# Implied waits left out, the last edge table's sums and the lo halves of W moved from GpSimd to VectorE, and every engine's steps in another order

**Profiler page.** The page is one execution under the profiler, slowest core; times in us unless marked ns, Lnnn a source line. Parts: engine busy times, 40 slices in busy tenths (PEclk is TensorE's granted clock), DMA queues, the critical chain, the costliest instruction groups (busy, mean ns, idle before and its releaser), DMA issues.

```text
span 116.0 us, 1990 instructions; the slowest of 8 cores (114.9 to 116.0 us)
## 1 busy us (share of the span) xinstructions
PE 106.4 (92%) x691; PEld 100.6 (87%) x691; DVE 85.3 (74%) x190; ACT 58.0 (50%) x107; POOL 24.4 (21%) x45
## 2 busy tenths in 40 slices
PE   4999888699989999999599999999999999999980
PEld 4987476599779999998399999999999999999970
DVE  5248989999899999999996959998959425024031
ACT  5231798866979999457276057293525032000000
POOL 6001399001000049999510000000000000000000
PEclk9999999976999999999999999999999999999999
DMA  3597879999800000550000000760007600002714
GB/s 85 103 281 160 213 237 320 321 310 311 232 17 0 0 6 0 157 205 0 0 6 0 0 0 0 196 174 0 0 0 201 167 0 0 0 0 107 199 55 181
DMA packets 5352, 12.30 MB, mean 106 GB/s; under 512 B 576, under 2 KB 2624, under 8 KB 5344
## 3 DMA queue, kind: packets, MB, share of 16 engines
q1 hardware_dynamic: 5344, 12.19, 36.3%
HBM read 10.09 MB, written 2.10 MB: 105 GB/s over the span
## 4 chain that ended last, share of the span: by engine, by line
PE 65%; DVE 18%; issue 8%; ACT 6%; POOL 0%; ACTq 0%; DVEq 0%; POOLq 0%
PE f1B L1329 11%; PE f2B L1329 9%; PE f0B L1329 8%; PE yB L1300 5%; PE yB L1131 3%; PE qrB L1272 3%; PE tB L1313 3%; PE f2B L1232 2%; PE qrB L1264 2%; DVE RR L901 2%; DVE TT L844 2%; ACT mid L567 2%; PE h0B L1300 2%; PE h1B L1198 2%; DVE WT L865 2%
## 5 line engine op out<-in xcount | busy, mean ns | idle before, releaser
L1329 PE MATMUL f1B<-WT,YT 128*128 128x384 f32 x96 | 18.4, 340 | 0.0
L1329 PE MATMUL f2B<-WT,YT 128*128 128x384 f32 x96 | 18.3, 338 | 0.0
L1329 PEld LDWEIGHTS f1B<-WT,YT 128*128 128x128 f32 x96 | 16.5, 188 | 0.1
L1329 PEld LDWEIGHTS f2B<-WT,YT 128*128 128x128 f32 x96 | 16.5, 188 | 0.0
L1329 PE MATMUL f0B<-WT,YT 128*128 128x292 f32 x96 | 14.2, 299 | 0.0
L1329 PEld LDWEIGHTS f0B<-WT,YT 128*128 128x128 f32 x96 | 13.3, 188 | 0.1
L417 POOL TENSOR_TENSOR WT<-stage,WT 128x768 fp32r<-128x768 f32 x4 | 10.1, 2525 | 15.8 <-ACT WT L586 15.8
L1300 PE MATMUL yB<-G,RR 128*128 128x256 f32 x72 | 9.5, 281 | 0.0
L411 POOL COPY Y<-y_fix 128x2 f32<-128x2 f32 x8 | 2.4, 309 | 31.5 <-PE tB L1313 25.7
L1300 PEld LDWEIGHTS yB<-G,RR 128*128 128x128 f32 x72 | 9.0, 189 | 0.0
L909 DVE SCALAR_TENSOR_TENSOR Y<-yB,d_all,mid 128x510 f32<-128x510 f32 x8 | 5.9, 744 | 4.1 <-PE yB L1300 4.1
(11 more groups left out here) (181 smaller groups left out, 218.8 us busy)
## 6 DMA issues: line engine op xcount, KB each, us to landing
rows<-x SPq DMA_DIRECT2D x4, 512.0 KB, 5.8
X<-x_pairs SPq DMA_DIRECT2D x3, 512.0 KB, 6.8
rows<-ffn_w SPq DMA_DIRECT2D x2, 768.0 KB, 13.6
stage<-ffn_w SPq DMA_DIRECT2D x2, 768.0 KB, 11.0
out<-rows SPq DMA_DIRECT2D x3, 512.0 KB, 4.4
stage<-ffn_w SPq DMA_DIRECT2D x2, 584.0 KB, 10.6
X<-x_first SPq DMA_DIRECT2D x2, 256.0 KB, 5.4
stage<-lora_b SPq DMA_DIRECT2D x1, 384.0 KB, 4.4
```

Source lines behind the costliest of these rows:

```text
L1329: mm = pe.matmul(fB[r][:, 0:n], YT[:, j % 2, w, c, :], WT[:, m, c, n0:n0 + n], start=(k == 0), stop=(k == FP - 1))
```

**Starting point.**

| what | value |
|---|---|
| median of 3 runs | 118.44 us (117.9 to 118.68) |
| the profiled execution | 118.36 us, span of its slowest core 116.0 us (the cores: 114.9 to 116.0 us) |
| TensorE matmuls busy | 106.4 us, 92% |
| VectorE busy | 85.3 us, 74% (190 instructions) |
| ScalarE busy | 58.0 us, 50% (107 instructions) |
| GpSimd busy | 24.4 us, 21% (45 instructions) |
| chain that ended last | TensorE 65%, VectorE 18%, issue 8%, ScalarE 6% |

**Computes.**

```python
# x (64, 64, 1024), style cond_512 (64, 128); each core has 8 of the 64
out = x
for i, typ in enumerate(('same', 'upsample', 'same', 'downsample')):
    s = style @ mod_w[i].T + mod_b[i]
    weight = SCALE * weights[i] * s[:, None, :, None]
    weight = weight * rsqrt(sum(weight * weight, (2, 3)) + EPS)[:, :, None, None]
    ...                                 # conv of that type, bias, blur
logits = out @ gate_w.T + expert_bias   # 4 experts
top1 = argmax(logits)
z = einsum('nh,erh->ner', out, lora_A); d = einsum('ner,ehr->neh', z, lora_B)
return x + out @ W_up.T + d[top1]
```

**Modification.**

1. Waits are left out that another wait of the same engine or of a step before it implies (for example those for `dve_zeros`, `pool_zeros` and `b0_ready` after their first use).
2. GpSimd no longer makes the sums of the last edge table. VectorE makes them in three instructions (five before), the last one a multiply and add.
3. GpSimd no longer makes the lo halves of W's third region. VectorE makes all of them.
4. The lists of steps of ScalarE, VectorE and TensorE are in another order. Their steps are otherwise the same.

The diff, cut; each order is shown up to the third region of the first product with W and its route:

```diff
@@ GpSimd
-            def y_tap_sums():
...
-                for n in range(2):
-                    pool.wait_ge(y_tap_sum, n + 1)
-                    nc.gpsimd.tensor_tensor(y_sum[:, 0, :, :], y_sum[:, 0, :, :], y_sum[:, 1, :, :], ALU.add).then_inc(y_tap_sum, 1)
...
-            def ffn_lo(r, c0):
-
-                pool.wait_ge(wt_hi[r], c0 // (CH // 2) + 1)
-                nc.gpsimd.tensor_tensor(ffn_part(LO, r, c0, c0 + 2), ffn_raw(r, c0, c0 + 2),
-                                        ffn_part(HI, r, c0, c0 + 2).bitcast(F32), ALU.subtract).then_inc(wt_lo[r], 1)
...
-            y_tap_sums()
             y_table()
             y_columns(0, 0)
             y_columns(0, 1)
-            ffn_lo(2, 0)
             y_columns(1, 0)
-            ffn_lo(2, 2)
             y_columns(1, 1)
-            ffn_lo(2, 4)
-            ffn_lo(2, 6)
             lora_lo()
@@ VectorE
+            def y_tap_sums():
+
+                dve.wait_ge(l_w3, 32)
+                nc.vector.tensor_tensor(y_sum[:, 0, :, :], taps[:, 1, 3:10:2, :], taps[:, 1, 0:7:2, :], ALU.add)
+                nc.vector.tensor_tensor(y_sum[:, 1, :, :], taps[:, 1, 2:9:2, :], taps[:, 1, 1:8:2, :], ALU.add).then_inc(y_tap_sum, 1)
+
+            def y_taps():
+                dve.wait_ge(y_tap_sum, 1)
+                nc.vector.scalar_tensor_tensor(flat(y_sum[:, 0, :, :]), flat(y_sum[:, 1, :, :]), BLUR[1] / BLUR[0], flat(y_sum[:, 0, :, :]),
+                                               ALU.mult, ALU.add).then_inc(y_taps_ready, 1)
...
             def h_join_sum(i, a):
 
                 dve.wait_ge(h_psum, upto(i, a))
-                dve.wait_ge(h_mid, three_upto(i, a))
-                dve.wait_ge(pool_zeros, 2)
-                if i > 1:
-                    dve.wait_ge(h_lo, split_upto(i - 1, a))
...
@@ VectorE, the order
...
             demod_roots()
-            scale_e2()
             scale_e3()
-            edge_biases()
+            y_tap_sums()
+            y_taps()
+            scale_b0()
+            scale_e1()
             r_tap_sums()
...
+            split_x(1, 0)
+            h_differences(0, 0)
+            edge_u_scale()
+            qr_table_lo()
+            edge_u_bias()
             scale_t(1, 0)
...
             edge_u_outermost()
-            qr_table_lo()
+            scale_t(1, 1)
             r_odd_from_psum(0, 0)
             r_odd_from_psum(0, 1)
-            scale_t(1, 1)
...
             split_x(2, 0)
...
+            route(0)
+            ffn_lo(2, 0)
+            ffn_lo(2, 2)
+            ffn_lo(2, 4)
+            split_x(2, 1)
+            yt_out(1, 0)
+            y_from_psum(1, 1)
...
+            ffn_lo(2, 6)
...
@@ TensorE, the order
...
             edge_u()
             make_r0()
+            conv_h(1, 0)
             edge_v()
-            conv_h(1, 0)
             make_q(1)
             edge_y()
-            conv_h(1, 1)
+            conv_y0(0)
             make_r(1)
...
-            turn_y(1, 0)
+            conv_y(1, 1)
+            make_r(2)
+            conv_h_sum(2, 0)
+            ffn(0, 2, 0, 6)
+            ffn(0, 2, 6, 12)
+            ffn(0, 2, 12, 18)
+            conv_h_sum(2, 1)
+            turn_z(0)
             conv_h_parts(2, 0)
-            conv_y(1, 1)
-            ffn(0, 2, 0, 6)
             make_q(3)
-            ffn(0, 2, 6, 12)
-            turn_z(0)
...
```

More of the change, by code:

```diff
@@ L481, in t_scale0 @@
             def t_scale0(a):
-                act.wait_ge(t_taps_ready, 1)
-                act.wait_ge(e3_ready, 1)
+                if a == 0:
+                    act.wait_ge(t_taps_ready, 1)
+                    act.wait_ge(e3_ready, 1)
                 nc.scalar.activation(t0(a), flat(t_const[:]), ACT.Copy, scale=col(E3, 0, a)).then_inc(t0_ready, 1)
             def q_scale0(a):
-                act.wait_ge(e2_ready, 1)
-                act.wait_ge(q_psum, 1)
+                if a == 0:
+                    act.wait_ge(e2_ready, 1)
+                    act.wait_ge(q_psum, 1)
                 nc.scalar.activation(q0(a), qrB[:, 4 * C * a:4 * C * (a + 1)], ACT.Copy, scale=col(E2, 0, a)).then_inc(q0_ready, 1)
             def split_x(i, a):
-                act.wait_ge(x_landed[i % 2], 16 * ((i + 1) // 2))
-                act.wait_ge(dve_zeros, 1)
-                act.wait_ge(s0_ready, 1)
+                if a == 0:
+                    act.wait_ge(x_landed[i % 2], 16 * ((i + 1) // 2))
+                if upto(i, a) == 3:
+                    act.wait_ge(dve_zeros, 1)
+                    act.wait_ge(s0_ready, 1)
                 if i > 1:
@@ L509, in h_from_psum @@
             def h_from_psum(i, a):
-                act.wait_ge(b0_ready, 1)
-                act.wait_ge(pool_zeros, 2)
+                if upto(i, a) == 1:
+                    act.wait_ge(b0_ready, 1)
+                    act.wait_ge(pool_zeros, 2)
                 act.wait_ge(h_psum, upto(i, a))
@@ L540, in h_split @@
                 act.wait_ge(h_diff, upto(i, a))
-                act.wait_ge(y_psum, upto(i - 1, a))
+                if i == 1:
+                    act.wait_ge(y_psum, upto(0, a))
                 nc.scalar.activation(G[:, a, HI, :, 0:N + 1], h_planes(i, a), ACT.Copy).then_inc(h_hi, 1)
@@ L561, in y_from_psum @@
             def y_from_psum(i, a):
-                act.wait_ge(edges_ready, 1)
+                if upto(i, a) == 1:
+                    act.wait_ge(edges_ready, 1)
                 act.wait_ge(y_x2, upto(i, a))
-                if i or a:
-                    act.wait_ge(y_out, upto(i, a) - 1)
                 nc.scalar.activation(mid[:, 0:S].rearrange("p (f m) -> p f m", f=2),
@@ L573, in yt_out @@
                 act.wait_ge(yt_psum, upto(i, a))
-                if i >= 2:
+                if i >= 2 and a == 0:
                     act.wait_ge(f_psum, 3 * i - 3)
@@ L590, in lora_hi @@
                 nc.scalar.activation(BT[:], lb_raw, ACT.Copy).then_inc(bt_hi, 1)
+            h_table_hi()
             h_table0(0)
-            h_table_hi()
+            h_table0(1)
             square_weights()
-            h_table0(1)
             root()
@@ L600, in _ @@
             h_from_psum(0, 0)
-            scale_t(1, 0)
[L602 to L607, removed]
+            split_x(1, 0)
+            q_scale0(0)
+            h_columns(0, 0)
+            q_scale0(1)
+            qr_table_hi()
+            scale_t(1, 0)
+            scale_t(1, 1)
             split_x(1, 1)
             r_from_psum(0, 0)
-            scale_t(1, 1)
             r_from_psum(0, 1)
             ffn_hi(0, 0)
+            h_from_psum(0, 1)
+            q_split(1, 0)
             ffn_hi(0, 1)
-            q_split(1, 0)
             q_split(1, 1)
@@ L617, in _ @@
             scale_t(2, 0)
-            h_from_psum(1, 1)
+            h_columns(0, 1)
+            h_columns(1, 0)
+            y_from_psum(0, 0)
             scale_t(2, 1)
             ffn_hi(1, 0)
-            h_columns(0, 1)
+            yt_out(0, 0)
             r_from_psum(1, 0)
-            h_columns(1, 0)
-            y_from_psum(0, 0)
+            y_from_psum(0, 1)
+            h_split(1, 0)
             r_from_psum(1, 1)
             r_split(1, 0)
+            h_from_psum(1, 1)
+            yt_out(0, 1)
@@ L627, in _ @@
+            scale_t(3, 0)
+            ffn_hi(1, 1)
             q_split(2, 0)
-            scale_t(3, 0)
             q_split(2, 1)
[L630 to L636, removed]
             h_columns(1, 1)
             y_from_psum(1, 0)
-            ffn_hi(2, 0)
+            scale_t(3, 1)
             h_split(1, 1)
             r_split(1, 1)
+            split_x(2, 0)
@@ L642, in _ @@
+            split_x(2, 1)
+            ffn_hi(2, 0)
+            ffn_hi(2, 1)
+            yt_out(1, 0)
+            y_from_psum(1, 1)
             r_from_psum(2, 0)
-            ffn_hi(2, 1)
+            lora_hi()
             h_sum_out(2, 0)
-            lora_hi()
+            z_out(0)
+            h_sum_out(2, 1)
             r_from_psum(2, 1)
-            yt_out(1, 0)
+            yt_out(1, 1)
+            q_split(3, 0)
+            q_split(3, 1)
             r_split(2, 0)
-            y_from_psum(1, 1)
@@ L650, in _ @@
-            split_x(2, 1)
-            q_split(3, 0)
             h_columns(2, 0)
-            z_out(0)
-            q_split(3, 1)
+            h_split(2, 0)
             split_x(3, 0)
-            yt_out(1, 1)
-            h_sum_out(2, 1)
-            h_split(2, 0)
             r_from_psum(3, 0)
             r_split(2, 1)
+            h_columns(2, 1)
             y_from_psum(2, 0)
-            h_columns(2, 1)
+            h_sum_out(3, 0)
             h_split(2, 1)
-            h_sum_out(3, 0)
+            yt_out(2, 0)
@@ L665, in _ @@
             split_x(3, 1)
             h_columns(3, 0)
-            yt_out(2, 0)
             y_from_psum(2, 1)
+            r_split(3, 0)
+            h_sum_out(3, 1)
             h_split(3, 0)
-            r_split(3, 0)
+            z_out(1)
+            yt_out(2, 1)
+            h_columns(3, 1)
             r_from_psum(3, 1)
```

(194 more changed lines are left out.)

29 lines of the change are left out of this document (7 added, 22 removed).

**Outcome.** The kernel now needs 4.0% less time.

The changed kernel took 113.75 us (median of 4 runs, 112.95 to 114.58) against 118.34 us for the kernel before in the same comparison: a ratio of 0.960, with a 95% interval of 0.956 to 0.965, or 4.6 us less. The prediction was 117.0 us, so the direction was right and the size was not: the time lies under the range of 115.0 to 119.4 us. Some executions of a kernel on all 8 cores take longer, with a lower granted clock on some cores; a ratio here compares executions without that.

What follows compares the result with a forecast made beforehand. The prediction took TensorE as full from about 57 us, leaving at most 4.9 us of earlier gaps, with VectorE as full ahead of 60 us. Its terms, -1.4 - 0.6 + 0.6 = -1.4 us, gave 117.0 us, range 115.0 to 119.4 us.

Steps and rivals of the forecast that it cites:

- The bound: TensorE never idle from about 57 us to its last matmul; only the gaps before it can give time, 4.9 us at most.
- the gain of the order: New order of steps closes TensorE's gaps: most of 1.4 us at the first route, half of 1.1 us at TT.
- the wait for the first route's zm: TensorE's gap between 50 and 60 us; the route now stands ahead of the third region's lo halves, -1.4 us.
- half of the wait for TT: TensorE's gap between 20 and 30 us; the second TT now stands ahead of R's odd taps, -0.6 us.
- VectorE's balance: VectorE ahead of 60 us: added lo halves (3.8 us) and sums (1.2 us) against time given back, +0.6 us net.
- The implied waits: Left-out waits, at 0.02 to 0.04 us each; with the smaller pieces they give VectorE back about 1 us.
- The place: Where the gain falls: 1.4 us at the first route's wait, 0.6 us at the earlier wait for TT.
- The way to the slower side: TensorE waits for 3.8 us of lo halves between route and third region's matmuls, ending near 120.0 us; slower by over 1%: 0.20.

**Why the prediction was wrong in size.**

The main cause of the 4.6 us is the new order of steps on a VectorE that no large GpSimd piece holds up. It keeps TensorE fed where it stood idle: on core 1 TensorE was idle for 5.3 us between 10 and 60 us (44.67 us busy), and is idle for 1.2 us now (48.80 us busy). Neither half does it alone. With only the pieces moved and the old order kept, the kernel took 120.07 us, 1.4% more than before. With the new order and only W's lo halves put back on GpSimd it took 125.2 us, against 113.75 us; in a run in which one die kept nearly its full clock, the fastest cores of that die still took 115.4 us, 5 us more than the changed kernel's, and those of the other die some 6 us more again, at a mean granted clock below 0.9. With only the edge table's sums put back, cores at full clock took 1.5 us longer.

- **The bound held.** The prediction said that from 57 us on TensorE has no gap, so that the time can only come from 4.9 us of gaps between 10 and 60 us. It read them on the slowest core, whose clock was at 0.83 from 20 to 30 us; on core 1, at 1.00, they are 5.3 us. On core 0 the last matmul ends 4.3 us earlier (107.6 against 111.8 us). Of this 3.4 us are gaps closed between 10 and 60 us; 0.4 us more idle ahead of 10 us goes off that. The remaining 1.3 us or so show as shorter busy time (103.5 against 104.9 us). They aren't faster matmuls: those with the second and third regions of W take 339 to 340 ns in both kernels. Counted from start to start, matmuls inside a group of one kind fill 82.0 us before and 82.1 us after, and the changes from one group to the next fill 28.0 us and 23.6 us. So the whole gain lies at the changes of group, and part of it in waits that the busy time covered.
- **The step that failed is the gain of the order.** The prediction took 1.4 us off for the wait for the first route's zm and 0.6 us for half of the wait for TT, VectorE's lo half of a table, and left the other 2.9 us of gaps as they were. About 4.1 us were closed on core 1. Both named waits went in full, and so did the waits for the R table (0.4 us), for the Q table's lo half (0.6 us) and for the last edge inputs (0.6 us), and a part of the one for the edge blur (0.7 to 0.5 us). I priced the new order by the two places that I had read; it had been laid out for all of them.
- **The second miss is VectorE's balance.** The prediction counted 5.0 us of work added and 4.4 us given back, and put the difference, 0.6 us, on the total time as a loss. Measured on core 0, 5.1 us were added (3.64 us of lo halves, 1.46 us of sums). What came back is 6.3 us of standing still: 3.7 us between 43 and 56 us (RR 1.67, TT 0.94, a sum of R 0.63, the route's sc 0.49), and 2.6 us between 14 and 20 us (TT 1.40, stat 0.44, two steps of the edge u 0.74). Busy time fell by 1.3 us, from 85.44 to 84.14 us. I took the first stretch's two largest steps, and of the second only TT, and read that one wrongly: it took 1.81 us on the slowest core and not 1.22 us, so that 1.4 us came back and not 0.8 us.
- **The implied waits were over-rated.** The prediction put 1 us on them and the smaller pieces together. With all of them put back the kernel took 113.46 us, no more than the 113.75 us without: a wait that is met long before costs nothing that shows here.
- **The place was half right.** With the new order only ahead of the first product with W, and the old one behind it, the kernel took 116.14 us. So about half of the gain (2.3 us; 1.1 us of 4.4 us by the spans of cores at full clock) is made ahead of that product. The rest comes behind it, where the first route now stands ahead of the lo halves. The prediction's sum had 1.4 us in that second part and 0.6 us in the first.
- **The way to the slower side did not come.** The prediction feared that TensorE would wait for the lo halves behind the route. In the changed kernel the first three of them end at 49.1 us, and no wait of TensorE for W is in its list. In the old order with the same pieces that wait is there (0.6 to 1.6 us).

VectorE's standing still looks like a lock and not like a slower rate. With W's lo halves back on GpSimd, its four pieces and the one behind them end at 46.1, 47.9, 49.7, 51.5 and 54.0 us, and the five stretched steps of VectorE end at 46.1, 47.9, 49.7, 51.7 and 54.5 us, each with such a piece or by up to its own length behind it. Two copies of one shape, 64x8, took 1.91 and 0.17 us, the long one beside GpSimd's sums. A step that reads PSUM and writes SBUF (R from qrB, 64x192) took 0.42 us beside GpSimd's lo half and 0.42 us without it. The Trainium skill, page "SBUF — State Buffer", section "SBUF: two separate sides", says that VectorE and GpSimd share a port pair by an exclusive lock that is held for a whole instruction, and that VectorE needs it in its two-port modes, or with two SBUF inputs beside a GpSimd step that reads SBUF; these rows agree with that.

**What to carry to other kernels.**

Where two engines share the fixed order of a tight chain, list all waits of the bounding engine ahead of its full stretch and ask of each whether the new order meets it; to price only two of them gave 2.0 us where about 4 us came. Add up what a GpSimd piece costs VectorE over its whole length (each VectorE step beside it against the same step alone): here 6.3 us of standing still stood against 5.1 us of moved work, and the busy time in the page hides it, since a step that stands still is counted as busy. A move and an order that are made for each other can't be priced one by one: here the move alone lost 1.7 us (0.7 us on cores whose clock did not fall) and the two together won 4.6 us. Compare cores at equal granted clock before a loss is put down to the change itself.

**What the runs showed of the hardware.**

- Short gaps of TensorE can cost more than their length, and don't always. With the edge table's sums on GpSimd core 0 had two gaps of 1.4 us, then 6 us (24 to 30 us) at a granted clock of 0.56, near the lower of its two levels (1.2 GHz), with 22 matmuls in them. Core 1 had the first gap alone; its clock fell earlier (0.67 from 16 to 20 us), and it held 41 matmuls at 1.00 from 24 to 30 us. With only the pieces moved, cores 0 and 1 both had a gap of 1.9 us at the same place: core 0 stayed at 1.00 and took 115.9 us, core 1 fell to 0.72 from 16 to 22 us and took 117.6 us. And the changed kernel's core 0 had a gap of 1.5 us and stayed at 1.00. What decides is not shown.
- With the lo halves on GpSimd the granted clock was 0.81 from 66 us to the end on all 8 cores (between the two levels), behind a gap of 3.5 us. A group of 18 matmuls with W took 3.81 us there, against 3.30 to 3.40 us at 1.00. In another execution of the same kernel only one die had the low clock (0.882 to 0.898 in the mean), and the other kept 0.971 to 0.985. The run with the new order alone had a gap of 6.6 us and stood at 1.00 again from 60 us on, so the gap's length doesn't decide it; what does stays open. The Trainium skill, page "TensorE: Matmul & The Clock Gate", section "Part 1: The HAM clock gate", tells of a peak-current limit of 13/16 for a whole die once three of its cores run dense matmuls. The 0.81 and that one die alone had it agree with this; the changed kernel, with TensorE busy for over 90% of the span on all 8 cores, stayed at 1.00, which does not.
- GpSimd is held up as well. Its lo half of 128x768 took 1.8 us (four in 7.26 us) where VectorE mostly stood still, and 2.92 and 2.59 us for the first two in the kernel before, where VectorE's two-input steps ran between.
